# Attention with an expert network in its gaps: weighted sums two steps at a time, three score slots, one PSUM bank for the expert tiles

### What is the reference?

```python
x = L0_attn_x                                  # (4, 2048, 256)
xn = layernorm(x)
qkv = xn @ W_qkv.T + b_qkv                     # 16 heads of 16
scores = q @ k.T / sqrt(16) - slope[h] * abs(i - j)
s = (softmax(scores) @ v) @ W_out.T + b_out
# router: sigmoid scores, best group of 2, top 2 of 8 experts, normalised weights
y[e] = (silu(xn @ w_gate[e]) * (xn @ w_up[e])) @ w_down[e]
g = silu(sum of chosen y[e] * weight[e] + shared expert)
return x + s * g
```

### What was edited?

The scores get a third slot, counted through across the batches. Weighted sums are done after every second step, two in a row. The room in PSUM comes from O, which has one bank for all heads instead of two, and from the expert tiles, whose parts share one bank F instead of TY and two halves of GU. A tile's parts now stand at four gaps in a row, and the next tile is turned only when the last one's result has been copied out. The router's two prefix products go through F one after the other, with `later` in place of `earlier`; this saves one subtraction on VectorE.

```diff
-SLOTS = 2
+SLOTS = 3
-FF_PARTS = {"turn": (0, 0), "take": (0, 1), "gate": (2, 0), "up": (3, 0), "tanh": (3, 1), "hid": (3, 2), "down": (5, 0), "y": (5, 1)}
+FF_PARTS = {"turn": (0, 0), "take": (0, 1), "gate": (1, 0), "up": (2, 0), "tanh": (2, 1), "hid": (2, 2), "down": (3, 0), "y": (3, 1)}
...
-    READ_AT = [None, *(min(FIRST_CHUNK[h] + 2, FIRST_CHUNK[h + 1] - 1) for h in range(1, H))]
+    READ_AT = [None, *(STEPS[CHUNKS[FIRST_CHUNK[h]].step].chunks[-1] for h in range(1, H))]
-    ff_gap = lambda n: FF_GAPS[n * len(FF_GAPS) // (4 * TILES_IN + 2)]
+    ff_gap = lambda n: FF_GAPS[n * len(FF_GAPS) // (4 * TILES_IN)]
...
         SC = r.ps("SC", [P, SLOTS, 2 * TB])
-        O = r.ps("O", [P, 2, TB])
+        O = r.ps("O", [P, TB])
-        TY = r.ps("TY", [P, TB])
-        GU = r.ps("GU", [P, 2, TILE_IN])
+        F = r.ps("F", [P, TB])
...
-                            mm = pe.matmul(SC[:, c % SLOTS, at:at + x1 - x0], K[par][side or 0][rows, k * P:(k + 1) * P],
+                            mm = pe.matmul(SC[:, (NC * b + c) % SLOTS, at:at + x1 - x0], K[par][side or 0][rows, k * P:(k + 1) * P],
...
-                        if n > 1:
-                            pe.wait_ge(out_ready, n - 1)
+                        if n > 0:
+                            pe.wait_ge(out_ready, n)
...
-                            mm = pe.matmul(O[VW * g:VW * (g + 1), par, col:col + width * len(mine)], V[par][:, k, :],
+                            mm = pe.matmul(O[VW * g:VW * (g + 1), col:col + width * len(mine)], V[par][:, k, :],
...
                 def turn_tile(i):
                     pe.wait_ge(xs_in[i % 2], 32 * (i // 2 + 1))
-                    if i > 1:
-                        pe.wait_ge(ff_y, i - 1)
+                    if i > 0:
+                        pe.wait_ge(ff_y, i)
...
                 def down(i):
                     pe.wait_ge(ff_hid, i + 1)
-                    if i + 1 < TILES_IN:
-                        pe.wait_ge(xT_ready, i + 2)
...
-                        if s > 0:
+                        if s > 0 and s % 2 == 0:
+                            weighted_sum(b, s - 2)
                             weighted_sum(b, s - 1)
+                    weighted_sum(b, NS - 2)
                     weighted_sum(b, NS - 1)
```

### Where does the old version spend its time?

The page is one execution under the profiler, slowest core; times in us unless marked ns, Lnnn a source line. Parts: engine busy times, 40 slices in busy tenths (PEclk is TensorE's granted clock), DMA queues, the critical chain, the costliest instruction groups (busy, mean ns, idle before and its releaser), DMA issues. The chain is left out here.

```text
span 2071.8 us, 41898 instructions
## 1 busy us (share of the span) xinstructions
PE 1895.8 (92%) x15981; PEld 690.6 (33%) x15982; DVE 1048.7 (51%) x2696; ACT 1709.1 (82%) x2076; POOL 465.0 (22%) x486
## 2 busy tenths in 40 slices
PE   2989998899999989999999989999999999999887
PEld 1555652222233333333333333333333331111233
DVE  4878757888333464333333543333334433444265
ACT  2878777899989877888998978888888889999833
POOL 0223210000222102222222012222221015565000
PEclk8999999899999999999999999999999999999999
DMA  9668754211334434343333534343345434444483
GB/s 321 207 207 266 232 153 99 54 45 37 105 90 115 126 91 121 100 117 94 107 105 97 147 95 119 101 112 109 97 112 122 104 87 123 125 115 131 130 278 123
DMA packets 193576, 265.23 MB, mean 128 GB/s; under 512 B 83104, under 2 KB 149984, under 8 KB 193120
## 3 DMA queue, kind: packets, MB, share of 16 engines
q1 hardware_dynamic: 160352, 171.26, 30.1%
q0 software_dynamic: 24576, 82.86, 13.2%
q10 hardware_dynamic: 8448, 8.39, 1.2%
HBM read 180.09 MB, written 90.46 MB: 131 GB/s over the span
## 5 line engine op out<-in xcount | busy, mean ns | idle before, releaser
L1329 ACT ACTIVATE probs_att<-SC_att 128x1024 f32<-128x1024 f32 (+8 forms) x1656 | 1445.0, 936 | 150.0 <-PE SC_att L1216 141.3
L1239 PE MATMUL O_att<-probs_att,V_att 128*32 128x512 f32 (+7 forms) x8192 | 866.9, 491 | 27.8 <-DVE probs_att L1355 26.9
L1355 DVE TENSOR_TENSOR probs_att<-probs_att,decay 128x128 f32<-128x128 f32 x1024 | 292.1, 291 | 732.1 <-ACT probs_att L1329 728.8
L1216 PE MATMUL SC_att<-Q,K_turned_att 64*128 64x512 f16 (+6 forms) x2124 | 440.1, 332 | 37.5 <-ACT probs_att L1329 30.4
L1216 PE MATMUL SC_att<-Q,K 64*128 64x512 f16 (+9 forms) x2100 | 403.1, 314 | 29.3 <-ACT probs_att L1329 17.4
L1216 PEld LDWEIGHTS SC_att<-Q,K_turned_att 64*128 64x128 f16 x2124 | 123.7, 93 | 739.6 <-ACT probs_att L1329 550.9
L1239 PEld LDWEIGHTS O_att<-probs_att,V_att 128*32 128x32 f32 x8192 | 166.5, 109 | 228.4 <-issue 166.7
L1172 POOL DMA_DIRECT2D ys<-ys_att x72 | 54.2, 753 | 835.2 <-DVE ys_att L1408 835.2
L1216 PEld LDWEIGHTS SC_att<-Q,K 64*128 64x128 f16 (+1 forms) x2100 | 122.7, 94 | 113.5 <-ACT probs_att L1329 76.5
L1167 POOL DMA_INDIRECT x<-xn,row_of_att x144 | 137.5, 955 | 47.2 <-issue 43.6
L1180 POOL DMA_INDIRECT x<-ys,place x128 | 125.4, 979 | 89.5 <-ACT probs_att L1329 64.0
(11 more groups left out here) (188 smaller groups left out, 1525.6 us busy)
## 6 DMA issues: line engine op xcount, KB each, us to landing
K<-k_stack SPq DMA_DIRECT2D x128, 256.0 KB
Q<-q_stack SPq DMA_DIRECT2D x128, 256.0 KB
ys<-ys_att POOLq DMA_DIRECT2D x72, 256.0 KB
x<-in_x SPq DMA_DIRECT2D x24, 512.0 KB, 6.2
k_stack<-inverse SPq DMA_DIRECT2D x96, 128.0 KB
q_stack<-inverse SPq DMA_DIRECT2D x96, 128.0 KB
xn<-x_tok SPq DMA_DIRECT2D x16, 512.0 KB, 6.3
values<-v_block_tok SPq DMA_DIRECT2D x16, 512.0 KB, 5.4
```

The source lines that it names most:

```text
L1216: mm = pe.matmul(SC[:, c % SLOTS, at:at + x1 - x0], K[par][side or 0][rows, k * P:(k + 1) * P], Q[par][rows, x0:x1], start=True, stop=True)
L1239: mm = pe.matmul(O[VW * g:VW * (g + 1), par, col:col + width * len(mine)], V[par][:, k, :], spans[:, j0:j0 + BPB * (len(mine) - 1) + 1:BPB ...
L1329: nc.scalar.activation(probs[chunk.step % DEPTH][:, chunk.base:chunk.base + chunk.width], SC[:, c % SLOTS, start:start + chunk.width], ACT ...
L1355: v.tensor_tensor(diag, diag, decay[:, chunk.head, :], ALU.mult).then_inc(faded, 1)
```

### What were the times without the change?

| what | before |
|---|---|
| time, median of 3 runs | 2075.97 us (2075.2 to 2079.82) |
| profiled execution: own time / span | 2073.74 us / 2071.8 us |
| TensorE (PE) busy | 1895.8 us, 92% |
| ScalarE (ACT) busy | 1709.1 us, 82% |
| VectorE (DVE) busy | 1048.7 us, 51% |
| GpSimd (POOL) busy | 465.0 us, 22% |
| exponentials, L1329 | 1656, 1445.0 us |
| weighted sums, L1239 | 8192 matmuls, 866.9 us |
| scores, L1216 | 4224 matmuls, 843.2 us |

### What was expected?

It took TensorE and ScalarE as nearly full where expert tiles ride along in attention, ScalarE idling mostly for scores. Gains of 75 and 10 us less 17 gave about 68 us: 2008 us, between 1965 and 2052.

### Faster or slower?

New time over old: 1.0115, so slower.

The changed kernel takes 2100.66 us (2098.47 to 2102.51, six runs) where the kernel before takes 2076.69 us (2073.32 to 2079.82, six runs beside them): ratio 1.0115, 95% interval 1.0102 to 1.0128. It is 24 us slower; 68 us faster was forecast.

A forecast was written before the change was run, and what follows sets the result against it.

The forecast's parts named there:

- TensorE saves about 0.25 us a pair, 88 us from 500 to 1700 us: Attention stage, 500 to 1700 us: joined scores save 0.1 us, fill between sums 0.15; about 350 pairs give 88 us.
- 75 of the 88 us show in the time: Attention stage, 500 to 1700 us: of 88 us work saved by pairing on TensorE, perhaps 75 us shorten the kernel.
- nothing can be won: From 1700 to 1900 us: ScalarE works 198.85 us, so no gain was expected there.
- The third slot gives one more exponential of cover: Score slots: one more exp, about 1.0 us, covers TensorE's work before its next scores; ScalarE's score waits were 114.5 us.
- two queued exps roughly hold the burst: Paired sums on TensorE: a burst of about 1.9 us, roughly covered by two queued exps on ScalarE.
- the 10 us of gain before 500 us: Before 500 us: a further gain of 10 us, added to the 75 us.
- the 350 pairs at 0.25 us: 500 to 1700 us: about 350 pairs of sums, each estimated to save 0.25 us on TensorE, 88 us.
- The one bank gives back 17 us: Expert tiles in one bank: TensorE waits at single-step gaps, estimated 0.24 us a tile, 17 us over 72 tiles.
- The strongest way to slower: One bank's chain, 3.43 us a tile, half exposed on TensorE: 1.7 us in 72 tiles, 123 us; about 2110 us.
- A chance of 0.11: Whole kernel: chance given to slower, against faster 0.84 and within 0.2% 0.05.

### Why was the prediction wrong?

**The main cause.** The time rose from 2076.69 to 2100.66 us. Taken apart: putting the expert tiles' parts into one PSUM bank, with one bank for O, took the kernel to 2103.71 us while it kept two slots and single sums; the third score slot brought that to 2082.24; doing the sums in pairs raised it to 2100.66. The pairs, meant to save, cost 18 us because they free the buffers of exponentials late. There are four such buffers, so the exponential of step s + 2 waits for the sum of step s - 2. Single sums do that sum at the end of step s - 1; in a pair it comes at the end of step s, a step late. In heads 1 to 3 a step is one chunk and takes about 0.7 us (33.4 us for 48 steps before), the four places are soon used up, and ScalarE waited 0.36 us in every pair: these heads took 39.2 us a batch instead of 33.2 to 33.7, and 17.6 of the 18 us lie in them. With the same memory handed out in halves, which gives one-chunk steps up to eight places, they took 29.4 to 29.9 us and the kernel 2043.23 us, with everything else of the change in place. The chain of waits around the tiles' bank stands beside it: with one step more behind the turn and behind the up product the kernel took 2069.17 us, and with both 2016.1 us.

**TensorE saves about 0.25 us a pair, 88 us from 500 to 1700 us: right.** There its busy time fell by 91 us, from 1140.9 to 1049.9. In the heads with tiles it fell by 43 us for 168 pairs, 0.26 us each, and a pair of sums of 512 columns took 1.92 us where a single one had taken 1.06; in heads 1 to 3 it fell by only 0.12 us each. Over the kernel it fell by 100 us, from 1895.8 to 1795.6.

**75 of the 88 us show in the time: wrong.** This is the step that failed first. Saved work on TensorE shows only where nothing but that work holds the chain. In the heads whose steps all have two chunks and which carry most of the tiles (11 to 15 of the first batch, 8 to 15 of the next two), TensorE's busy time fell by 43 us against the kernel before and the time rose by 10, from 747.9 to 757.7 us. Pairs against single sums changed it by 0.6 us: the gate product of an expert tile lost the sum that had stood before it and waited 67.1 us from 450 to 1750 us instead of 3.5. With the tiles' parts respaced these heads fell to 734.2 us. In the last batch, where ScalarE is full and I wrote that nothing can be won, the heads 8 to 15 gained 3.5 us of 238.3. The Trainium skill, "Perfetto Trace Analysis", section Identifying the Most-Contended Engine, warns that TensorE's busy share is not a good measure of its distance from the roofline. The trace agrees in this: for all but the same matmuls (15981 and 15980) the busy time differs by 100 us, and the kernel with less of it took 24 us longer.

**The third slot gives one more exponential of cover: right, but it was not the next limit.** ScalarE's waits for scores fell from 117.2 to 21.8 us between 450 and 1750 us, and in the kernel with single sums the slot alone was worth 21.5 us. I looked at the ring of score slots and left out the ring behind it, the four buffers that the exponentials fill; "two queued exps roughly hold the burst" is true only if they have a place to write. ScalarE's waits for a sum, 160.6 us from 450 to 1750 us and none before, are waits for a place in that ring. In heads 1 to 3 the late sum alone makes them, 8.5 us a batch, and with up to eight places they are gone. In the heads with most tiles they are 81.6 us; there the pair itself is held up by the gate product that waits ahead of it, and one step more behind the turn and the up product took them to 16.7 us. The Trainium skill, "Perfetto Trace Analysis", section Optimization Strategy, says that the same gap repeating on the engine that should be full can mean too few buffers for the next tile. The gap of 0.36 us in every pair of heads 1 to 3 is such a one, and more places removed it.

**Heads 1 to 3, where a step has one chunk, had no term of their own.** Those of the first batch stood in the 10 us of gain before 500 us, those of the others among the 350 pairs at 0.25 us; together they gave a loss of 23 us.

**The one bank gives back 17 us: mis-sized.** I took a few tenths of wait where a gap is a single step, 0.24 us a tile on average. A tile has six gaps, one at every step with two chunks, and its four parts stand at 0, 1, 3 and 4. So the gate product comes one step behind the turn in 69 of 72 tiles and the down product one step behind the up product in all, where the kernel before had three in most tiles. Gate and down products waited 92.6 us from 450 to 1750 us, 1.3 us a tile; the gate product's 64 waits were 1.05 us each. As time, one step more at both places gave back 31 us; the one bank for the tiles and the one for O, in the kernel with two slots and single sums, had cost about 27 together. The Trainium skill, "Perfetto Trace Analysis", section Matmuls, says that independent groups of matmuls should rotate through different PSUM banks so that one's evacuation overlaps the next. The turn of the next tile, which needs nothing of the last tile but its bank, agrees: respaced, it waited 14.8 us for VectorE's copies of the last result. The gate product is no such case, since it reads what VectorE copies; it needs distance, and a second bank by itself would not end its wait.

**The strongest way to slower** was the chain of VectorE's copies and products between the parts of a tile in one bank, half exposed on TensorE, 123 us, with 2110 us as the time. The direction was right and the size in waits not far off (92.6 us), but it named only the bank; the third slot made up for most of the bank's cost, and the late release was in no part of the text. That 2110 lies close to the measured 2100.66 is luck: the waits cost 31 us of time, not 123, and 18 us came from the pairs. A chance of 0.11 was too little where the forecast gain of 88 us and this loss of 123 us were of one size.

**What stays open.** Half buffers were not tried with single sums, so how much of their 57 us a kernel without pairs would have is not known. For heads 1 to 3 it can be little: with single sums TensorE is busy for 33.1 of the 34.8 us there. With each pair done one step earlier the kernel took 2110.93 us, and the heads with most tiles took 38 us more. For 37.5 us of them the granted clock stood at its lower level, 1.2 GHz of 2.4, which by my estimate costs at most 19 us; where the rest came from is not settled. One bank of O was not tried apart from the tiles' bank. Five full buffers were not tried.

### What carries over to other kernels?

Before work is put off and batched, list every buffer that its end sets free, and count how many steps the producer may run ahead at the shortest step of the kernel, not at the commonest: here the ring of four made no wait in two-chunk steps without tiles (heads 8 to 15 of the last batch) and was too short for one-chunk steps of 0.7 us. Time taken off a busy engine is a gain only after the waits around it are looked at; work that goes may have been the cover of another engine's latency. A wait for an instruction whose result the waiter does not read is a wait for a buffer: look for what holds that instruction up. When parts that wait for each other share one bank, put the spare steps where the consumer waits (here behind the turn and the up product), and take the distances from the plan's own list of gaps.

### What did the runs show that I had not expected?

- With single sums and one bank for the tiles, the third score slot was worth 21.5 us, all but nothing of it in the heads with most tiles (758.5 against 758.3 us) and nothing in heads 1 to 3 (139.2 us both). It paid mostly in heads 4 to 7 and 8 to 10 of the first batch (522.5 against 506.2 us).
- With pairs and enough places for the exponentials, heads 1 to 3 ran at 29.4 to 29.9 us a batch, 11% under the 33.2 to 33.7 us of the kernel before. There TensorE had been busy all the time, 33.4 us a batch, and was now busy for 28.1. With four full buffers the same pairs had cost 4.4 us a batch against single sums.
